# Who rounds the keys and queries, and when the first maxima are split: a macaron block on one core

## The chip, the core and the metric

The kernel runs on one core of a Trainium2 chip. The metric is the device time of one execution in microseconds (us). TensorE multiplies matrices, VectorE (DVE in the profile), ScalarE (ACT) and GpSimd (POOL) work on tiles of 128 partitions, and SyncE (SP) issues most of the transfers. The engines run beside each other and are ordered only by semaphores. SBUF is the memory on the core; PSUM, where TensorE writes its results, has eight banks of 2 KB in each partition.

## The reference

The input is x, 4 x 1024 tokens of width 128, in float32. Three residual steps follow, the first and the last alike:

```
x = x + 0.5 * ffn(layernorm(x))        # layer 0
x = x + retention(layernorm(x))
x = x + 0.5 * ffn(layernorm(x))        # layer 1, the same weights

ffn(x):
    h = layernorm(x) * g1 + b1
    q, k, v = h @ Wq, h @ Wk, h @ Wv                # 16 heads of width 8
    x = x + softmax(q @ k.T / sqrt(8)) @ v @ Wo      # for each batch and head, 1024 x 1024 scores
    m = layernorm(x) * g2 + b2
    best two of 8 experts for each token, weights from softmax(m @ Wg)
    x + weighted sum of gelu(m @ W1[e] + b1[e]) @ W2[e] + b2[e] over those two
```

The change lies in the attention of both layers, where keys and queries are made ready.

## The kernel before

**Work and order.** A layer runs `project`, `attend` and `mix`; between the layers stands `retain`. The tokens are cut into 8 chunks of 512. The 64 pairs of batch and head are cut into 16 groups of four heads, and `attend` walks over g = -1, 0, ..., 15. In stage g the engines weigh group g (scores, exponentials, sums with v) and beside it find the row maxima of group g + 1. Each stage has 16 steps s. The stage g = -1 has no scores yet: it finds the maxima of group 0, and beside them chunks 2 to 7 are projected.

**Parts of bf16.** Keys and queries are float32, but the scores are made of bf16 products. So each key and query is split into three bf16 parts: the value rounded, what is left rounded again, and what is left of that. ScalarE copies k or q of a chunk from its PSUM bank to `raw[a]` (line 730; a = 0 for k, 1 for q; one buffer for each, so chunk c's copy waits until chunk c - 1 is split). Then `parts` (lines 375 to 378) makes the three parts in four steps: cast, subtract, cast, subtract. For chunks 0 and 1 VectorE runs it in `project`, for chunks 2 to 7 GpSimd in `split_chunk`. The parts lie in `part_sb[a]`, which has room for two chunks (half c % 2). SyncE writes each to DRAM (`write_parts`, line 393), and a group's rows come back as stacks (`load_stacks`, line 410, 24 transfers for a group). A chunk may only overwrite its half of `part_sb` when the writes of the chunks before its pair have landed: the semaphore `part_written`.

**Jobs beside the maxima.** `asides` puts the jobs in the steps of g = -1: turn (transpose the normed tokens, TensorE line 1411, copied by ScalarE line 722), k and q (line 1440, copied line 730), v (line 1446, copied line 733). Chunks 2 and 3 stand in step 0; chunk 4 in steps 1 to 4 (turn, k, q, v, one a step), chunk 5 in 5 to 8, chunk 6 in 9 to 12, chunk 7 in 13 to 15, its v in group 0. Job "nm" of group 0's first half stands in step 12, ahead of v6. All these jobs and all scores go in one order through a ring of three PSUM banks: TensorE may begin a job only when ScalarE has copied the one three places ahead of it (`s_slot`). The order is turn4, k4, q4, v4, turn5, k5, q5, v5, turn6, k6, q6, nm, v6, turn7, k7, q7. So turn5 waits for k4, and v6 for k6.

**Maxima.** In each step `top` makes scores for two banks twice (line 1522) and VectorE reduces them (line 979): two reductions a step, 32 a group, through two pairs of banks. Behind step 8's first reduction VectorE combines the first half's maxima (`both_halves`, line 987), and GpSimd splits them into bf16 parts (`split_max`, lines 545 to 548). TensorE turns them (line 1491), ScalarE copies them (line 760), and SyncE writes them to DRAM and loads them under the queries (`stack_max`, lines 418 and 423). The scores of a half (line 1508) wait for that, in steps 0 and 8.

**Queues in g = -1.** GpSimd splits chunks 2 to 5, then the first half's maxima of group 0, then chunks 6 and 7; in stage 0 the second half's maxima follow. SyncE loads the stacks of groups 0 and 1, writes chunks 2 to 5, stacks group 0's first maxima, writes chunks 6 and 7; in layer 0 alone it then issues six clears (`clear_rows`, line 451). In stage 0 it loads group 2's stacks and only then stacks group 0's second maxima.

Of the kernel before, what the change touches and what calls it, by code (L numbers as in the profile page):

```python
# [23 lines left out]
ALU = mybir.AluOpType  # L24
ACT = mybir.ActivationFunctionType
# [10 lines left out]
CHUNKS = TILES // 4  # L36
# [89 lines left out]
def mixed_batch(g):  # L126

    return g // 4 - 1 if g >= 4 else None
# [52 lines left out]
def s_bank(i):  # L181
    return RING[i % len(RING)]
# [38 lines left out]
def macaron(nc, x_in, small_in, w, out):  # L221
    with ExitStack() as ctx:  # L222
        def sb(name, shape, dt=F32):
            return ctx.enter_context(nc.sbuf_tensor(name, shape, dt))

        def sem(name):
            return ctx.enter_context(nc.semaphore(name))
# [3 lines left out]
        qkv = sb("qkv", [P, 3 * TILES * D])  # L231
# [66 lines left out]
        with ExitStack() as phase:  # L298
            def at_(name, shape, dt=F32):
# [9 lines left out]
        part_sb = [qkv[:, 6144 + 1536 * i:7680 + 1536 * i].bitcast(BF16).rearrange("p (a n) -> p a n", a=3)  # L309
                   for i in range(2)]  # L310
        raw = [qkv[:, 9216 + 512 * i:9728 + 512 * i] for i in range(2)]
        left = qkv[:, 10240:10752]
        az = [qkv[:, 10752 + 512 * i:11264 + 512 * i] for i in range(2)]
        y_sb = qkv[:, 0:2 * TILES * D].rearrange("p (k c n) -> p k c n", k=2, c=KT)
        plan = qkv[0:1, 6144:6144 + 9 * MOE_TILES * EXPERTS].rearrange("o (a n) -> o a n", a=9)
# [23 lines left out]
        split_done = [sem("k_split"), sem("q_split")]  # L339
        part_written = sem("part_written")  # L340
# [31 lines left out]
        def parts(eng, chain, room, a, half):  # L372

            dst = [part_sb[a][:, i, half * 512:half * 512 + 512] for i in range(3)]
            chain.link(eng.tensor_copy(dst[0], raw[a]))
            chain.link(eng.tensor_tensor(room, raw[a], dst[0], ALU.subtract))
            chain.link(eng.tensor_copy(dst[1], room))
            return eng.tensor_tensor(dst[2], room, dst[1], ALU.subtract)
# [128 lines left out]
        def _(pool):  # L507
# [4 lines left out]
            chain = Chain(pool, pool_seq, apart)  # L512
            def constant_parts():

                for i in range(2):
                    pool.memset(vst[i][:, :, :, :], 0.0)
                pool.memset(nm[:, :, :].bitcast(F32), 0.0)
                for i in range(3):
                    last = pool.memset(ks[i][:, :, :], 1.0)
                chain.link(last)  # L520
                for i in range(2):
                    last = pool.memset(vst[i][:, :, :, DH:DH + 1], 1.0)
                chain.link(last)
                pool.nop(nofuse=True).then_inc(stacks_clear, 1)
# [11 lines left out]
            def split_max(layer, g, half):  # L536

                G = layer * GROUPS + g
                pool.wait_ge(neg_ready, 2 * G + half + 1)
                if g:  # L540
                    pool.wait_ge(s_filled, S_SLOT[layer, "nm", g - 1, half] + 1)
                col = nm[:, half, 0:48].rearrange("p (h i r t) -> p i h r t", h=2, i=3, r=PAIRS)
                a = negm[:, half, :].rearrange("p (t r h) -> p h r t", h=2, r=PAIRS)
                r = negr[:, half, :].rearrange("p (h r t) -> p h r t", h=2, r=PAIRS)
                chain.link(pool.tensor_copy(col[:, 0], a))  # L545
                chain.link(pool.tensor_tensor(r, a, col[:, 0], ALU.subtract))
                chain.link(pool.tensor_copy(col[:, 1], r))
                pool.tensor_tensor(col[:, 2], r, col[:, 1], ALU.subtract).then_inc(nm_ready, 1)

            def split_chunk(layer, c):  # L550

                for a, name in ((0, "k"), (1, "q")):
                    pool.wait_ge(s_taken, S_SLOT[layer, name, c] + 1)
                    pool.wait_ge(part_written, 32 * (layer * CHUNKS + c // 2 * 2))
                    parts(pool, chain, left, a, c % 2).then_inc(split_done[a], 1)

            def residual(layer, c):

# [86 lines left out]
            def attend(layer):  # L645
                constant_parts()
                pool.wait_ge(norm_ready, 2 * layer + 1)
                pool.memset(carry[:, :], 0.0)
                for g in range(-1, GROUPS):
                    b, gi = mixed_batch(g), g % 4  # L650
                    if g >= 0:
                        split_max(layer, g, 1)
                    if g + 1 < GROUPS:
                        values(layer, g + 1)
                    if b is not None and gi < 2:
                        residual(layer, 2 * b + gi)
                    if b is not None and gi == 3:
                        scatter(layer, b, range(0, KT // 2))
                    if g < 0:
                        for c in range(2, 6):  # L660
                            split_chunk(layer, c)
                    if g + 1 < GROUPS:
                        split_max(layer, g + 1, 0)
                    if g < 0:
                        for c in range(6, CHUNKS):
                            split_chunk(layer, c)
                    if b is not None and gi < 2:
                        norm2(layer, 2 * b + gi)
                    if b is not None and gi == 2:
                        add_before(layer, b)  # L670
                    if b is not None and gi == 3:
                        scatter(layer, b, range(KT // 2, KT))
# [26 lines left out]
        def _(act):  # L699
# [15 lines left out]
            def aside(layer, job):  # L715

                i = S_SLOT[(layer,) + job]
                act.wait_ge(s_filled, i + 1)
                bank = ps[:, s_bank(i), :]
                what = job[0]  # L720
                if what == "turn":
                    act.activation(ah[job[1] % 2], bank, ACT.Identity, scale=cols[:, 0:1],  # L722
                                   bias=cols[:, 1:2]).then_inc(s_taken, 1)
                    if 2 <= job[1] < CHUNKS - 2:
                        normed(layer, job[1] + 2)
                elif what in ("k", "q"):
                    a, c = "kq".index(what), job[1]
                    if layer or c:
                        act.wait_ge(split_done[a], layer * CHUNKS + c)
                    act.activation(raw[a], bank, ACT.Copy).then_inc(s_taken, 1)  # L730
                elif what == "v":
                    b, half = job[1] // 2, job[1] % 2
                    act.activation(values_of[b][:, 4 * half:4 * half + 4, :],
                                   bank.rearrange("p (t n) -> p t n", t=4), ACT.Copy).then_inc(s_taken, 1)
                elif what == "cx":
                    act.activation(cxt[job[1] % 2], bank, ACT.Copy).then_inc(s_taken, 1)
                elif what == "wo":
                    if layer or job[1]:
                        act.wait_ge(x_halved, layer * CHUNKS + job[1])
                    act.activation(wo_out, bank, ACT.Copy).then_inc(s_taken, 1)  # L740
                elif what == "zt":
                    act.activation(mtf[job[1] % 2], bank, ACT.Identity, scale=cols[:, 2:3], bias=cols[:, 3:4]).then_inc(s_taken, 1)
                elif what == "lg":
                    b, half = job[1] // 2, job[1] % 2
                    if layer * BATCH + b:
                        act.wait_ge(lm_ready, layer * BATCH + b)
                    act.activation(gate[:, 0, 4 * half:4 * half + 4, :],
                                   bank[:, 0:4 * EXPERTS].rearrange("p (t e) -> p t e", t=4),
                                   ACT.Copy).then_inc(s_taken, 1)
                elif what == "pre":  # L750
                    act.activation(pos[:, :, :], bank[:, 0:KT * EXPERTS].rearrange("p (t e) -> p t e", t=KT),
                                   ACT.Copy).then_inc(s_taken, 1)
                elif what == "cnt":
                    act.activation(counts[:, :], bank[:, 0:EXPERTS], ACT.Copy).then_inc(s_taken, 1)
                else:
                    g, half = job[1:]
                    G = layer * GROUPS + g
                    if G:
                        act.wait_ge(nm_written, 16 * (2 * G + half - 1))
                    act.activation(nmt[0:48, half, :], bank.bitcast(BF16)[0:48, 0:P], ACT.Copy).then_inc(s_taken, 1)  # L760
# [1037 lines left out]
```

## Time and profile before

| what | us |
|---|---|
| median of 3 runs | 1941.96 |
| lowest and highest | 1939.66, 1943.11 |
| the profiled execution | 1945.23 |
| its span | 1943.4 |
| TensorE busy | 1740.8 (90%) |
| VectorE busy | 1516.4 (78%) |
| ScalarE busy | 1408.1 (72%) |
| GpSimd busy | 623.8 (32%) |

The rows further down are read so: a line of the timeline has the start, the time taken, the engine, the line of the program, the operation, what it writes and reads, and how many instructions were merged; in square brackets the idle time of the engine before it and what the profile takes for its releaser. A wait for several semaphores is put down to one of them, so a releaser that had long been done is not the true one. "SPq" is SyncE issuing transfers, not the transfers themselves.

### The profile page before, as it was taken

To read this page: it belongs to the slowest core of one execution; us is meant where nothing else is said; L and a number is where in the kernel's file an instruction comes from. 1 tells how busy PE (TensorE), PEld (TensorE's weight loads), DVE (VectorE), ACT (ScalarE), POOL (GpSimd) and SP (SyncE) were. 2 spreads that over 40 slices of the span, in tenths; PEclk is the share of its full clock that TensorE was granted. 3 is DMA by queue.
4 is the path that set the end of the run, shared out by engine and by line. 5 is a ranking of instruction groups with operands and counts; after the bars stand their busy time and mean duration, and the time that the engine had idled before them with its cause. 6 is when DMAs were issued, how large, how long until landed. Compare 5 with 4: busy or idle time off the path is not lost. (4 is left out here: it accounts for less than half of the span.)

```text
span 1943.4 us, 41646 instructions
## 1 busy us (share of the span) xinstructions
PE 1740.8 (90%) x15692; PEld 764.2 (39%) x15692; DVE 1516.4 (78%) x2379; ACT 1408.1 (72%) x2773; POOL 623.8 (32%) x964
## 2 busy tenths in 40 slices
PE   3889999999999998998486899999999999998994
PEld 2322223223223235898273222232223223237894
DVE  4979998999999973544555899999998999944444
ACT  4479988888888886443235599988888888895441
POOL 4600023152133304575014500131242152133663
PEclk9889999999999999999697799999999999999997
DMA  3332223210010003675203200100110110015776
GB/s 117 136 120 75 81 98 111 88 46 19 19 40 24 15 3 119 204 243 171 87 0 98 83 19 20 35 19 19 30 30 19 29 47 19 2 34 170 219 245 199
DMA packets 82964, 153.05 MB, mean 79 GB/s; under 512 B 19472, under 2 KB 46608, under 8 KB 82768
## 3 DMA queue, kind: packets, MB, share of 16 engines
q1 hardware_dynamic: 73680, 131.67, 21.4%
q0 software_dynamic: 9088, 18.76, 2.7%
q8 instruction: 123, 2.02, 0.4%
q14 instruction: 73, 0.60, 0.1%
HBM read 93.93 MB, written 56.44 MB: 77 GB/s over the span
## 5 line engine op out<-in xcount | busy, mean ns | idle before, releaser
L979 DVE TENSOR_REDUCE nmax<-ps 128x2 f32<-128x1024 f32 x1024 | 1189.7, 1217 | 107.2 <-PE ps L1522 104.8
L803 ACT ACTIVATE pbuf<-ps 128x512 f32<-128x512 f32 x2048 | 1107.0, 596 | 152.4 <-PE ps L1508 132.8
L1537 PE MATMUL ps<-pbuf,vst 128*32 128x256 f32 x8192 | 655.8, 392 | 17.1 <-ACT ct L780 17.1
L1522 PE MATMUL ps<-ks,qs 48*128 48x512 bf16 x2048 | 400.5, 387 | 35.7 <-DVE nmax L979 26.0
L1508 PE MATMUL ps<-qs,ks 51*128 51x512 bf16 x2048 | 412.8, 389 | 9.5 <-DMA qs<-nm_scratch 7.6
L1537 PEld LDWEIGHTS ps<-pbuf,vst 128*32 128x32 f32 x8192 | 163.5, 108 | 378.4 <-issue 237.4
L545 POOL CAST nm<-negm 128x16 bf16<-128x16 f32 x64 | 13.1, 204 | 805.3 <-DVE negm L987 805.3
L1508 PEld LDWEIGHTS ps<-qs,ks 51*128 51x128 bf16 x2048 | 104.2, 93 | 422.3 <-ACT pbuf L803 357.9
L852 ACT ACTIVATE mh<-ps,wt 128x256 f32<-128x256 f32 x312 | 126.2, 471 | 142.1 <-PE ps L1646 142.1
L641 POOL DMA_INDIRECT y_scratch<-ysb,goes x156 | 151.2, 969 | 84.6 <-DVE ysb L1303 48.6
L612 POOL DMA_INDIRECT rows_scratch<-zn,idx x128 | 124.3, 971 | 105.7 <-DVE idx L1203 56.6
L1646 PE MATMUL ps<-mx,wt 128*128 128x256 f32 x624 | 150.0, 384 | 3.1 <-DVE mx L1285 3.1
L1658 PE MATMUL ps<-wt,mh 128*128 128x128 f32 x1248 | 151.9, 275 | 0.0
L1522 PEld LDWEIGHTS ps<-ks,qs 48*128 48x128 bf16 x2048 | 100.4, 95 | 117.6 <-DVE nmax L979 82.3
L1658 PEld LDWEIGHTS ps<-wt,mh 128*128 128x128 f32 x1248 | 145.7, 192 | 0.1
L1646 PEld LDWEIGHTS ps<-mx,wt 128*128 128x128 f32 x624 | 113.3, 192 | 16.3 <-DVE mx L1285 3.9
L1291 DVE TENSOR_TENSOR my<-ps,wt 128x256 f32<-128x256 f32 x78 | 33.1, 425 | 88.7 <-PE ps L1658 87.4
L1285 DVE TENSOR_SCALAR mx<-ps,small 128x256 f32<-128x256 f32 x78 | 42.4, 543 | 57.7 <-PE ps L1638 57.2
L964 DVE RECIPROCAL rden<-ps 128x16 f32<-128x16 f32 x64 | 16.0, 250 | 60.2 <-PE ps L1411 60.2
L1411 PE MATMUL ps<-small,qkv 128*128 128x128 f32 x128 | 23.2, 310 | 40.7 <-ACT qkv L711 37.1
L730 ACT ACTIVATE qkv<-ps 128x512 f32<-128x512 f32 x32 | 19.1, 596 | 54.2 <-PE ps L1440 31.3
L1440 PE MATMUL ps<-ah,small 128*128 128x512 f32 x64 | 44.5, 807 | 4.0 <-ACT ah L722 4.0
(213 smaller groups left out, 1256.3 us busy)
## 6 DMA issues: line engine op xcount, KB each, us to landing
wt<-in_w SPq DMA_DIRECT2D x78, 578.0 KB
rows_scratch<-wt SPq DMA_DIRECT2D x52, 417.5 KB, 4.5
part_scratch<-qkv SPq DMA_DIRECT2D x32, 384.0 KB, 2.6
ks<-part_scratch SPq DMA_DIRECT2D x384, 32.0 KB
qs<-part_scratch SPq DMA_DIRECT2D x384, 32.0 KB
xt<-rows_scratch SPq DMA_DIRECT2D x78, 130.0 KB
qkv<-y_scratch SPq DMA_DIRECT2D x16, 512.0 KB, 7.0
y_scratch<-ysb,goes POOLq DMA_INDIRECT x156
```

What stands on the lines that cost most here:

```text
L612: pool.indirect_dma_start(rows_dram, bass.IndirectOffsetOnAxis(ap=idx[:, b * KT + t, k:k + 1], axis=0), zn2[:, b % 2, k, t, :], None).then ...
L641: pool.indirect_dma_start(y_dram, bass.IndirectOffsetOnAxis(ap=goes[n % NY][:, h:h + 1], axis=0), ysb[n % NY][:, h, :], None).then_inc(y_s ...
L803: act.activation(pbuf[:, step % 3, u, :], ps[:, s_bank(i), :], ACT.Exp, scale=SCALE).then_inc(s_taken, 1)
L852: act.activation(mh[n % 2][:, f, :], ps[:, 2 + 2 * (n % 2) + f // 2, f % 2 * SLOTS:f % 2 * SLOTS + SLOTS], ACT.Gelu_apprx_tanh, bias=wt[n ...
L979: dve.tensor_reduce(nmax[:, half, kh, 4 * j + 2 * u:4 * j + 2 * u + 2], ps[:, bank:bank + 2, :], AX.X, ALU.max, negate=True).then_inc(max_ ...
L1285: dve.tensor_scalar(mx[n % 2][:, :], ps[:, 2 + 2 * (n % 2), 0:SLOTS], cols[:, 2:3], cols[:, 3:4], ALU.mult, ALU.add).then_inc(mx_ready, 1)
L1440: mm(ps[:, bank, :], wqkv_sb[:, first:first + D], ah[c % 2], start=True, stop=True).then_inc(s_filled, 1)
L1508: mm(ps[:, bank, :], ks[G % 3][rows, u // 2, s % 8 * P:(s % 8 + 1) * P], qs[G % 3][rows, u // 2, s // 8 * 512:s // 8 * 512 + 512], start=True,
L1522: last = mm(ps[:, bank + hb, :], qs[G % 3][rows, pair, first:first + P], ks[G % 3][rows, pair, kh * 512:kh * 512 + 512], start=True, stop= ...
L1537: last = mm(ps[32 * u:32 * u + 32, PV_BANK, cut], vst[G % 2][:, s % 8, u, :], pbuf[:, (G * 16 + s) % 3, u, cut], start=(s % 8 == 0 and par ...
L1646: last = mm(ps[:, 2 + 2 * (n % 2) + f // 2, f % 2 * SLOTS:f % 2 * SLOTS + SLOTS], wt[n % NWT][:, f * P:(f + 1) * P], mx[n % 2][:, :], star ...
L1658: last = mm(ps[:, 6 + n % 2, h * D:(h + 1) * D], mh[n % 2][:, f, h * P:(h + 1) * P], wt[n % NWT][:, FF + f * P:FF + (f + 1) * P], start=(f ...
```

## The change

It has three parts. ScalarE, for k and q of chunks 2 to 7, waits for `part_written` as GpSimd did, writes the first (rounded) part from the bank to `part_sb`, and then copies the bank to `raw[a]` as before. GpSimd's `split_chunk` neither makes the first part nor waits for `part_written`, and has a room `left[a]` for k and for q instead of one. And GpSimd splits the first half's maxima behind chunk 4, not behind chunk 5. SyncE's order is not changed, nor are chunks 0 and 1.

```diff
-        left = qkv[:, 10240:10752]
+        left = [qkv[:, i:i + 512] for i in (10240, 11776)]
...
                 for a, name in ((0, "k"), (1, "q")):
                     pool.wait_ge(s_taken, S_SLOT[layer, name, c] + 1)
-                    pool.wait_ge(part_written, 32 * (layer * CHUNKS + c // 2 * 2))
-                    parts(pool, chain, left, a, c % 2).then_inc(split_done[a], 1)
+                    dst = [part_sb[a][:, i, c % 2 * 512:c % 2 * 512 + 512] for i in range(3)]
+                    chain.link(pool.tensor_tensor(left[a], raw[a], dst[0], ALU.subtract))
+                    chain.link(pool.tensor_copy(dst[1], left[a]))
+                    pool.tensor_tensor(dst[2], left[a], dst[1], ALU.subtract).then_inc(split_done[a], 1)
...
                     if g < 0:
-                        for c in range(2, 6):
+                        for c in range(2, 5):
                             split_chunk(layer, c)
                     if g + 1 < GROUPS:
                         split_max(layer, g + 1, 0)
                     if g < 0:
-                        for c in range(6, CHUNKS):
+                        for c in range(5, CHUNKS):
                             split_chunk(layer, c)
...
                     if layer or c:
                         act.wait_ge(split_done[a], layer * CHUNKS + c)
+                    if c >= 2:
+                        act.wait_ge(part_written, 32 * (layer * CHUNKS + c // 2 * 2))
+                        act.activation(part_sb[a][:, 0, c % 2 * 512:c % 2 * 512 + 512], bank, ACT.Copy)
                     act.activation(raw[a], bank, ACT.Copy).then_inc(s_taken, 1)
```

## Rows read from the trace of the kernel before

**Rows 1.** The page's costliest groups, VectorE's reductions: busy, mean ns, idle before.

```profile
L979 DVE TENSOR_REDUCE nmax<-ps 128x2 f32<-128x1024 f32 x1024 | 1189.7, 1217 | 107.2 <-PE ps L1522 104.8
```

**Rows 2.** The timeline, layer 0, from k4's copy on, across the engines.

```profile
51.93 0.60 ACT L730 ACTIVATE qkv<-ps 128x512 f32<-128x512 f32 x1 [1.95 <-PE ps L1440]
...
53.05 2.76 SPq L393 DMA_DIRECT2D part_scratch<-qkv  x4
...
55.21 12.54 DVE L979 TENSOR_REDUCE nmax<-ps 128x2 f32<-128x1024 f32 x11 [0.38 <-PE ps L1522]
...
57.95 0.66 PE L1411 MATMUL ps<-small,qkv 128*128 128x128 f32 x4
...
58.64 0.78 ACT L722 ACTIVATE ah<-ps,small 128x512 f32<-128x512 f32 x1 [1.53 <-PE ps L1411]
...
59.47 0.61 POOL L375 CAST qkv<-qkv 128x512 bf16<-128x512 f32 x1 [7.40 <-ACT ah L722]
```

**Rows 3.** The timeline, layer 0: GpSimd's steps on k4 and TensorE's k5.

```profile
60.16 1.15 POOL L376 TENSOR_TENSOR qkv<-qkv 128x512 f32<-128x512 f32 x1
60.21 1.13 PE L1440 MATMUL ps<-ah,small 128*128 128x512 f32 x2
...
63.16 0.61 POOL L375 CAST qkv<-qkv 128x512 bf16<-128x512 f32 x1
```

**Rows 4.** The timeline, layer 1: two copies of ScalarE back to back.

```profile
1050.97 0.60 ACT L730 ACTIVATE qkv<-ps 128x512 f32<-128x512 f32 x1 [2.21 <-POOL qkv L378]
1051.46 0.59 ACT L733 ACTIVATE qkv<-ps 128x512 f32<-128x512 f32 x1
```

**Rows 5.** The timeline, layer 0: VectorE's two minima of line 987, GpSimd beside the first.

```profile
67.55 1.16 POOL L376 TENSOR_TENSOR qkv<-qkv 128x512 f32<-128x512 f32 x1
67.67 1.07 DVE L987 TENSOR_TENSOR negm<-nmax 128x16 f32<-128x16 f32 x1
...
88.58 0.16 DVE L987 TENSOR_TENSOR negm<-nmax 128x16 f32<-128x16 f32 x1
```

**Rows 6.** The timeline, layer 0: from GpSimd's first split of maxima to chunk 6.

```profile
74.24 0.20 POOL L545 CAST nm<-negm 128x16 bf16<-128x16 f32 x1
...
75.38 2.36 DVE L979 TENSOR_REDUCE nmax<-ps 128x2 f32<-128x1024 f32 x2 [0.99 <-PE ps L1522]
...
75.78 2.02 PE L1446 MATMUL ps<-small,ah 128*128 128x128 f32 x8
...
76.99 0.61 POOL L375 CAST qkv<-qkv 128x512 bf16<-128x512 f32 x1 [1.69 <-DMA part_scratch<-qkv]
...
78.38 10.28 DVE L979 TENSOR_REDUCE nmax<-ps 128x2 f32<-128x1024 f32 x9 [0.64 <-PE ps L1522]
```

**Rows 7.** The timeline, layer 0: GpSimd's end of q7, and TensorE's stall in group 0.

```profile
90.66 1.15 POOL L378 TENSOR_TENSOR qkv<-qkv 128x512 bf16<-128x512 f32 x1
...
113.55 0.60 PE L1508 MATMUL ps<-qs,ks 51*128 51x512 bf16 x2 [7.55 <-DMA qs<-nm_scratch]
```

**Rows 8.** SyncE's writes of the parts (line 393): from issue to landing.

```profile
DMA to landing us min/median/max: 2.5/2.6/4.7
```

**Rows 9.** The timeline, layer 1, in the same stage and the start of group 0.

```profile
1066.08 0.61 POOL L375 CAST qkv<-qkv 128x512 bf16<-128x512 f32 x1 [7.82 <-DMA part_scratch<-qkv]
...
1092.63 0.60 ACT L730 ACTIVATE qkv<-ps 128x512 f32<-128x512 f32 x1 [3.10 <-PE ps L1508]
...
1099.36 3.49 DVE L979 TENSOR_REDUCE nmax<-ps 128x2 f32<-128x1024 f32 x3 [1.96 <-PE ps L1522]
...
1109.67 10.28 DVE L979 TENSOR_REDUCE nmax<-ps 128x2 f32<-128x1024 f32 x9 [0.67 <-PE ps L1522]
```

**Rows 10.** Windows of 2 us: PE, PEld, DVE, ACT, POOL busy (instructions), clock, DMA share, GB/s.

```profile
68.00:70.00 2.00, 0.27 (x4) 0.08 (x2) 2.00 (x3) 0.76 (x2) 1.86 (x3) 1.00 0.50 171
...
74.00:76.00 2.00, 2.00 (x7) 0.43 (x7) 1.01 (x2) 0.60 (x1) 1.08 (x5) 0.50 0.39 134
...
1104.00:1106.00 2.00, 2.00 (x17) 0.51 (x13) 0.91 (x2) 1.11 (x4) 0.00 (x0) 0.50 0.30 97
```

## The prediction

> **What bounds the kernel now.** I read the page's groups first. The span is mostly attention, and there VectorE's row maxima are the heaviest group: 1024 reductions of 1217 ns [rows 1]. They follow each other at 12.54/11 = 1.14 us [rows 2]. A group has 32 of them, so a stretch in which VectorE idles is time added to the end, unless a later stall takes it up.
>
> The change touches only the stage ahead of group 0 (g = -1) and what hangs on it, once in each layer. So I read that stage in the timeline, layer 0 first. I number group 0's reductions 0 to 31; 6 to 16 are the row of eleven [rows 2], 24 to 31 the first eight of the row of nine, so that the stage's maxima are done at 78.38 + 8 x 1.14 = 87.5 [rows 6]. Two waits in it matter. GpSimd's first split of chunk 4 sat idle for 7.40 us and began at 59.47 [rows 2]; the profile names a ScalarE instruction, but ScalarE had copied k4 at 51.93 to 52.53. What came last was the landing of the four writes of chunks 2 and 3 that SyncE issued from 53.05 to 55.81. And after the first group's split, GpSimd waited 1.69 us more for chunk 5's writes, and began k6 at 76.99 [rows 6].
>
> Layer 0 has a second bound behind the stage. GpSimd ends q7 at 90.66 + 1.15 = 91.81; then SyncE issues the write, six clears, 24 loads of stacks and only then group 0's second maxima, and TensorE stands 7.55 us until 113.55 [rows 7]. It would have gone on at 106.0. So in layer 0 the end of GpSimd's q7 sets the restart, 113.55 - 91.81 = 21.7 us later, all SyncE and DMA. Layer 1 has no clears and no such stall.
>
> **Part by part.**
>
> *GpSimd loses a cast.* From a cast to the next step is 60.16 - 59.47 = 0.69 us; the three steps that stay take 63.16 - 60.16 = 3.00 us [rows 2, 3]. Over the eight parts of chunks 4 to 7 that is 5.5 us less. In chunks 2 and 3 it is hidden: SyncE is issuing loads until 53.05 and writes nothing before. The second room for the difference (`left`) costs nothing: GpSimd's steps run one by one either way.
>
> *ScalarE gains an activation for each part.* The trace shows no copy from a bank to bf16 of this size. Nearest is the f32 copy of the same bank, 0.60 us, two of them 1051.46 - 1050.97 = 0.49 us apart [rows 4]. So a pair takes about 0.49 + 0.60 = 1.1 us; the ends for the added one are 0.2 us (the smallest cast of a tile, on GpSimd [rows 6]) and 0.78 us (the wider form with scale and bias [rows 2]). I take 0.5. The 12 parts of a layer lie where ScalarE mostly waits; only the pairs in the chain below count.
>
> *The wait for the writes moves from GpSimd to ScalarE.* This is the edit that costs. Queued behind ScalarE's k4 are q4, v4 and turn5; TensorE's score ring has three banks, and turn5 is three jobs behind k4, so TensorE can't turn chunk 5, nor reach any later maximum, before k4 is copied. Before, turn5 ran at 57.95 [rows 2]. Now ScalarE starts k4 when the writes have landed, 59.4, and has copied it at 60.5; turn5 runs at 60.6, and reduction 10, which began at 55.21 + 4 x 1.14 = 59.8, begins at about 61.9. ScalarE then does q4 (to 61.7), v4 (62.2), turn5 (63.0); only then k5 can run on TensorE, 1.13 us [rows 3], and reduction 12 starts at 64.5 instead of 62.05. The lag is **2.5 us**.
>
> *The split behind chunk 4.* GpSimd ends q4 at about 60.6 + 2 x 3.0 = 66.7. Before, it went straight on with k5. Now it must first wait for VectorE's minimum (line 987), behind reduction 16, which ends at 67.75 + 2.5 = 70.2. So GpSimd idles nearly 4 us, and k5 and q5 move behind the split. The minimum itself took 1.07 us in the first stage, and 0.16 us at 88.58 [rows 5]: it started inside GpSimd's subtraction from 67.55, and ended with it at 68.7. In the new order GpSimd stands idle there, so I take 0.16: minimum ready at 70.4.
>
> By the Trainium skill (SBUF — State Buffer, section "SBUF: two separate sides"), VectorE with two SBUF inputs and GpSimd share a port pair under an exclusive lock, held for a whole instruction. Rows 5 agree: 1.07 against 0.16 us. By the rule the reorder gives 0.9 us back, as taken; if 1.07 were the minimum's own cost, every lag below would be 0.9 us larger.
>
> *The chain that follows.* The split takes 76.99 - 1.69 - 74.24 = 1.06 us [rows 6]: 71.5. k5 and q5: 2 x 3.0, 77.5. SyncE writes q5, and ScalarE's k6 now waits for its landing. Before, from q5's end to k6's start were 76.99 - 74.24 = 2.7 us; landings have a median of 2.6 and a longest of 4.7 [rows 8]. So k6 starts at 80.2 and is copied at 81.3. v6 is three jobs behind it in the ring, so TensorE stands from about 77 until then. v6 takes 1.1 us (its time at the full clock) to 2.02 [rows 6], the next maximum 0.4 to 0.65. Reduction 24 starts at 82.8, against 78.38 [rows 6]: **4.4 us** late.
>
> *Layer 0's end.* From 82.8 the reductions go at 1.14 again: k7 is ready for GpSimd at about 87.9, and q7 ends at 87.9 + 6.0 = 93.9, 2.1 us after 91.81. The stall's end follows it: restart at 115.7. The 4.4 us of lag are swallowed by it (TensorE would be there at 110.4, and stands 5.3 us). Layer 0 costs +2.1 us at the full clock.
>
> *Layer 1.* The first wait has the same form (7.82 us, chunk 4 begun at 1066.08 [rows 9]). No stall behind swallows the lag, so it counts in full: 4.4 us, and up to 2.0 more if the landing takes 4.7. Against it, ScalarE's q7 waited at 1092.63 for GpSimd's split of q6, and VectorE idled 1.96 us soon after [rows 9]; GpSimd is no longer late there: 1.5 us back. Layer 1: +3 to +5, I take +4.
>
> *The clock.* TensorE was busy only 0.27 of the 2 us from 68 to 70, and in 74 to 76 it is granted 0.50, the lower level of 1.2 GHz; so it is in 1104 to 1106 [rows 10]. At that level VectorE idled 0.99 us behind a q job, before 75.38 [rows 6]. The change adds two idle stretches in a stage, of 2.6 and over 4 us. What that costs is not in the trace; the ends are -3.5 us (a slow stretch in layer 1's group 0 goes, where the 6 reductions from 1099.36 to 1109.67 took 10.3 us instead of 6 x 1.14 = 6.8 [rows 9]) and +8 us (four slow k or q jobs more in each layer). I take +2.
>
> **Sum.** 2.1 + 4 + 2 = +8 us. The profiled execution took 1945.23 us, 3.3 over the median of 1941.96; a difference carries over, so 1941.96 + 8 = **1950.0 us**.
>
> **Rivals.**
> - *The clock turns it.* TensorE's clock falls after both idle stretches in both layers: reductions behind k5, q5, k7 and q7 come 1 us late each. 1942 + 6 + 8 = 1956. For it: the slow stretch at 74 follows a pause [rows 10]. Against: the pause at the landing is short.
> - *Hardly any cost.* Layer 0's stall swallows all but 2.1, layer 1 costs 3, and its slow stretch in group 0 is gone (-3.5): 1943.6. For it: that stretch comes in one layer and not in the other, so it hangs on timing. Against: it needs luck in one layer only.
> - *Faster.* GpSimd's q7 decides, and it comes sooner by its shorter steps. In before it ends 91.81 - 87.5 = 4.3 us behind the last reduction; with three steps and no arrears 1.9. That takes 2.4 us off layer 0's stall and 1.96 + 0.9 off layer 1: 1942 - 5 = 1937. It decides from the point where ScalarE's two waits for landings hold nobody, that is if chunks 2 and 3 had landed before turn5's 57.95. The row of 59.47 speaks against it: SyncE's issues before it don't move.
> - *The waits are as said, but the ring isn't:* if TensorE ran past turn5, only ScalarE would be late, and the answer is the rival before. The code's ring is fixed, so I give it nothing of its own.
>
> **Chances.** Forecast 0.58, clock 0.17, hardly any cost 0.17, faster 0.08. A measurement of this kernel tells about 0.2% (3.9 us) from nothing: faster is 0.09 (its rival and a tail), within 0.2% 0.13, slower 0.78. The forecast's own range is 1946 to 1954; to leave out 2 in 10 at most I reach to 1942 and 1957.
>
> **What would show it.** ScalarE's first bf16 copy of k4 waits some 7 us and starts near 59.4; VectorE idles about 2 us before reduction 10; GpSimd waits about 4 us before its first split of maxima, and the minimum there takes 0.16 us; ScalarE's k6 waits until after 80, TensorE stands some 4 us before v6 and VectorE as long before reduction 24; layer 0's restart moves from 113.55 to some 116. I am wrong if k4 is copied before 57, if reduction 24 starts by 79, or if group 0's second half in layer 0 starts before 113.5.

## The result, and the profile after

| | before | after |
|---|---|---|
| median | 1942.88 us (6 runs) | 1957.12 us (6 runs, 1951.37 to 1964.13) |
| ratio | | 1.0076, 95% interval 1.0061 to 1.0091 |
| the profiled execution, and its span | 1945.23, 1943.4 | 1954.01, 1952.2 |

The medians differ by 14.2 us; by the ratio the change costs 14.8 us (11.9 to 17.7). The forecast was 1950.0 with a range to 1957.0: the right way, by the right waits, and too small.

VectorE's reductions take what they took, and it idles 6.7 us more in front of them [rows 1]:

```profile
L984 DVE TENSOR_REDUCE nmax<-ps 128x2 f32<-128x1024 f32 x1024 | 1189.7, 1216 | 113.9 <-PE ps L1527 111.2
```

The first wait, in the timeline of layer 0, answers to [rows 2]. TensorE's and VectorE's lines are 5 higher than before, ScalarE's rounding is line 734:

```profile
59.10 0.60 ACT L734 ACTIVATE qkv<-ps 128x512 bf16<-128x512 f32 x1 [9.27 <-DMA part_scratch<-qkv]
59.59 0.59 ACT L735 ACTIVATE qkv<-ps 128x512 f32<-128x512 f32 x1
...
60.33 0.63 PE L1416 MATMUL ps<-small,qkv 128*128 128x128 f32 x4 [2.45 <-ACT qkv L735]
...
61.32 2.35 DVE L984 TENSOR_REDUCE nmax<-ps 128x2 f32<-128x1024 f32 x2 [1.62 <-PE ps L1527]
...
62.36 2.08 PE L1445 MATMUL ps<-ah,small 128*128 128x512 f32 x2 [0.87 <-ACT ah L724]
...
65.02 2.35 DVE L984 TENSOR_REDUCE nmax<-ps 128x2 f32<-128x1024 f32 x2 [1.35 <-PE ps L1527]
```

ScalarE rounds k4 at 59.10, when the writes have landed; turn5 moves from 57.95 to 60.33 and reduction 10 from 59.8 to 61.32, 0.6 us sooner than forecast. The added activation takes 0.60 us, and a pair starts 0.49 us apart, as taken. New is k5: it runs 2.08 us and not 1.13 [rows 3], VectorE idles 1.35 us behind it, and the way from reduction 10 to 12 takes 3.7 us where 2.6 was forecast.

The second wait, against [rows 5, 6]:

```profile
71.39 0.16 DVE L992 TENSOR_TENSOR negm<-nmax 128x16 f32<-128x16 f32 x1
...
71.62 0.20 POOL L545 CAST nm<-negm 128x16 bf16<-128x16 f32 x1 [5.28 <-DVE negm L992]
...
77.56 1.15 POOL L557 TENSOR_TENSOR qkv<-qkv 128x512 bf16<-128x512 f32 x1
...
81.39 0.60 ACT L734 ACTIVATE qkv<-ps 128x512 bf16<-128x512 f32 x1 [9.19 <-DMA part_scratch<-qkv]
...
82.52 2.08 PE L1451 MATMUL ps<-small,ah 128*128 128x128 f32 x8 [4.70 <-ACT qkv L735]
...
85.18 4.62 DVE L984 TENSOR_REDUCE nmax<-ps 128x2 f32<-128x1024 f32 x4 [5.71 <-PE ps L1527]
...
88.14 2.07 PE L1445 MATMUL ps<-ah,small 128*128 128x512 f32 x2
...
90.79 5.81 DVE L984 TENSOR_REDUCE nmax<-ps 128x2 f32<-128x1024 f32 x5 [0.99 <-PE ps L1527]
```

GpSimd stands 5.28 us in front of the minimum; q5 is split at 78.71 and landed by 81.39, 2.68 us later; TensorE waits 4.70 us in front of v6 and VectorE 5.71 in front of reduction 24. v6, and k7 behind it at 88.14, run at 2.08 and 2.07 us, and VectorE idles 0.99 us once more before reduction 28.

Layer 0's end, against [rows 7]:

```profile
96.33 1.15 POOL L557 TENSOR_TENSOR qkv<-qkv 128x512 bf16<-128x512 f32 x1
...
117.68 0.39 PE L1513 MATMUL ps<-qs,ks 51*128 51x512 bf16 x2 [0.83 <-DMA qs<-nm_scratch]
```

q7 is split at 97.48, 5.7 us later than before, and TensorE goes on 4.1 us later than before. It had stood only 0.83 us and not 7.55, so the steps behind the stall ran at full pace here. In two further profiles of the same kernel TensorE stood 3.93 and 5.26 us. Over four profiles each, q7's end moved from 91.9 to 97.7 and the restart from 113.2 to 119.0: both 5.8 us, so the restart does follow q7.

Layer 1, against [rows 9]:

```profile
1093.41 4.62 DVE L984 TENSOR_REDUCE nmax<-ps 128x2 f32<-128x1024 f32 x4 [5.71 <-PE ps L1527]
...
1108.62 3.49 DVE L984 TENSOR_REDUCE nmax<-ps 128x2 f32<-128x1024 f32 x3 [1.74 <-PE ps L1527]
```

The wait in front of reduction 24 is the same as in layer 0.

And the clock, in windows of 4 us, columns as in [rows 10]: 0.50, the lower level, behind both waits.

```profile
62.00:66.00 4.00, 3.64 (x7) 1.14 (x8) 2.65 (x3) 2.92 (x7) 3.77 (x5) 0.50 0.29 98
...
86.00:90.00 4.00, 3.56 (x9) 0.92 (x7) 3.80 (x4) 0.78 (x1) 2.49 (x3) 0.50 0.41 138
```

### The profile page after: what moved, and what is told of

It is laid out like the page before. It is cut to its first block and busy times, and to the rows that moved or that the text cites. A ratio compares the mean times of both kernels' runs of the same rounds, so it can differ in the third digit from the quotient of the medians.

```text
span 1952.2 us, 41622 instructions
## 1 busy us (share of the span) xinstructions
PE 1751.0 (90%) x15692; PEld 770.5 (39%) x15692; DVE 1515.8 (78%) x2379; ACT 1418.3 (73%) x2797; POOL 609.4 (31%) x940
## 5 line engine op out<-in xcount | busy, mean ns | idle before, releaser
L1445 PE MATMUL ps<-ah,small 128*128 128x512 f32 x64 | 49.9, 896 | 5.4 <-ACT ah L724 5.4
L734 ACT ACTIVATE qkv<-ps 128x512 bf16<-128x512 f32 x24 | 14.3, 598 | 53.5 <-DMA part_scratch<-qkv 37.6
```

Source lines behind the costliest of these rows:

```text
L1445: mm(ps[:, bank, :], wqkv_sb[:, first:first + D], ah[c % 2], start=True, stop=True).then_inc(s_filled, 1)
```

## The experiments

Times are differences from the kernel before on the same chip, worked out from the ratio and its interval.

| kernel | ratio | us against before |
|---|---|---|
| the change (first timing) | 1.0076 | +14.8 (+11.9 to +17.7) |
| the change, timed twice more | 1.0083, 1.0077 | +16 (+11 to +21), +15 (+10 to +20) |
| ScalarE's part alone | 1.0021 | +4.1 (+1.4 to +6.8) |
| GpSimd's order alone | 1.0050 | +9.7 (+6.0 to +13.4) |
| the same again | 1.0035 | +6.8 (+4.3 to +9.3) |
| the change with room | 0.9970 | -5.8 (-8.4 to -3.1) |
| room, old order | 0.9992 | -1.6 (-3.7 to +0.8) |
| the change, waits filled | 1.0064 | +12.4 (+9.5 to +15.3) |
| the change in layer 0 alone | 1.0022 | +4.3 (+1.6 to +7.0) |
| the change in layer 1 alone | 1.0046 | +8.9 (+5.6 to +12.0) |
| SyncE's queue alone | 0.9977 | -4.5 (-6.6 to -2.3) |
| the change and SyncE's queue | 1.0055 | +10.7 (+7.4 to +14.2) |
| the change, room and SyncE's queue | 0.9954 | -8.9 (-12.0 to -5.8) |

**ScalarE's part alone.** The order goes back:

```diff
-                        for c in range(2, 5):
+                        for c in range(2, 6):
...
-                        for c in range(5, CHUNKS):
+                        for c in range(6, CHUNKS):
```

> Only ScalarE's part of the change: it rounds from the bank and waits for the landings; GpSimd splits the first maxima behind chunk 5, as before. Theory (the waits cost): the first wait stays, k4 is copied at 59 to 60 and VectorE idles about 2 us before reduction 10. The second goes: k5 and q5 need not stand behind the maxima, q5 is split by about 72.5, its writes have landed by 75, and k6 is copied before TensorE wants v6 at about 77. So the last reduction comes 3 to 5 us late in each layer instead of 7; total +3 to +7 us over before, about 1948. Rival (the 24 added activations cost by themselves, in ScalarE's queue or at the banks): the whole +14 us stays, 1957.

Measured +4.1 us. The first wait is still there, the second hidden. Its timeline in layer 0:

```profile
76.28 0.60 ACT L734 ACTIVATE qkv<-ps 128x512 bf16<-128x512 f32 x1 [4.71 <-DMA part_scratch<-qkv]
...
77.50 3.48 DVE L984 TENSOR_REDUCE nmax<-ps 128x2 f32<-128x1024 f32 x3 [0.84 <-PE ps L1527]
```

k6 is copied before TensorE wants v6; the 5.7 us in front of reduction 24 are gone. The activations by themselves don't cost 14 us. The profile doesn't show the +4.1: its two attention stretches (table below) are no longer than the kernel before's, and its execution was one of the faster of the twelve (1944.55, median 1947.94).

**GpSimd's order alone**, twice: the kernel before with the two ranges of the change.

> Only GpSimd's order: it splits the first maxima behind chunk 4, still makes all three parts itself and still waits for the landings. Theory: no ScalarE wait at k4. GpSimd ends q4 at 66.9, waits 1 us for the minimum at 67.9, splits until 69.1, k5 and q5 end at 76.5, chunk 6 starts when they have landed, 79.2, against 76.99, and q7 ends at 94, 2.2 us later than before. Layer 0's restart moves from 113.6 to 115.8, layer 1 loses up to 2 us at the start of group 0: +2 to +4 us, about 1946. Rival (the activations cost by themselves): the order is harmless, within 1 us of before.

> GpSimd's new order alone, unchanged, timed and profiled again, because +9 us was over the +2 to +4 that the waits account for. Theory (late splits of q6 hold ScalarE's q7 and the first exponentials, and a slow clock comes with it): again +7 to +10 over before, with VectorE idle 2 to 3 us around reductions 33 and 34 in both layers, which the kernel before has at 1 to 2. Rival (the first timing was a high draw): +2 to +4.

Measured +9.7 and +6.8 us, over my +2 to +4. The steps are as expected. From layer 0 of the first:

```profile
68.30 0.20 POOL L545 CAST nm<-negm 128x16 bf16<-128x16 f32 x1 [1.21 <-DVE negm L987]
...
79.47 0.61 POOL L375 CAST qkv<-qkv 128x512 bf16<-128x512 f32 x1 [2.73 <-DMA part_scratch<-qkv]
...
87.00 0.60 ACT L730 ACTIVATE qkv<-ps 128x512 f32<-128x512 f32 x1 [3.10 <-POOL qkv L378]
...
90.64 1.23 DVE L979 TENSOR_REDUCE nmax<-ps 128x2 f32<-128x1024 f32 x1 [1.24 <-PE ps L1522]
...
93.73 3.49 DVE L979 TENSOR_REDUCE nmax<-ps 128x2 f32<-128x1024 f32 x3 [1.87 <-PE ps L1522]
```

Chunk 6 begins 2.5 us late. Then ScalarE's q7 waits for q6's split until 87.00, the first exponentials queue behind it, and VectorE idles before reductions 33 and 34; I had priced q7's end, not this. Both timings are on the theory's side, so the order costs by itself. Its profiles explain a part only: their attention stretches are 2.8 us longer than before's, the +2 to +4 of the first forecast, and profiles of the kernel before have idle times of 1.9 us before reductions 33 and 34 too. What makes up the rest of the 7 to 10 us is open. That +4 and +7 to +10 add up to nearly the change's +14.8 doesn't explain the change either: its largest wait, 5.7 us before reduction 24, is in neither run. It needs both parts: ScalarE waits for the landing, and the new order makes that landing late.

**The change with room.** A second pair of part buffers in columns that the attention's result fills later, with a semaphore for each pair, and a wait where the result is first written:

```diff
+        part_b = [qkv[:, 1536 * i:1536 + 1536 * i].bitcast(BF16).rearrange("p (a n) -> p a n", a=3)
+                  for i in (0, 1)]
+        def part_of(a, c):
+            return (part_sb, part_b)[c // 2 % 2][a]
...
-                        act.wait_ge(part_written, 32 * (layer * CHUNKS + c // 2 * 2))
-                        act.activation(part_sb[a][:, 0, ...
+                        if layer or c >= 4:
+                            act.wait_ge(part_written[c // 2 % 2], 64 * (2 * layer + c // 4))
+                        act.activation(part_of(a, c)[:, 0, ...
```

> The whole change, with all its activations and its order, but with a second pair of buffers for the parts, in columns that hold the attention's result later on. Chunks 2, 3, 6 and 7 use it, so ScalarE waits for writes that landed long before, never for those just issued. Theory: both of ScalarE's waits go; k4 is copied at 52, reduction 24 starts within 1 us of before's 78.4, GpSimd ends q7 some 2 us sooner than 91.8, and the time falls to 1936 to 1941, below before. Rival (activations): it stays at 1955 to 1957, since each of them is still there.

Measured -5.8 us: some 20 us under the change, with every one of its activations. In its layer 0:

```profile
52.30 0.60 ACT L741 ACTIVATE qkv<-ps 128x512 bf16<-128x512 f32 x1 [1.95 <-PE ps L1454]
...
68.49 0.20 POOL L551 CAST nm<-negm 128x16 bf16<-128x16 f32 x1 [8.94 <-DVE negm L1001]
...
72.81 9.14 DVE L993 TENSOR_REDUCE nmax<-ps 128x2 f32<-128x1024 f32 x8 [0.99 <-PE ps L1536]
```

GpSimd idles even longer in front of the minimum, 8.94 us, and it costs nothing: no landing stands behind it. The row of eight runs through reduction 24 (20 to 27) without a pause. So the waits for the landings are the cost, and the rival of the activations falls.

**Room, old order**: the same, with the ranges of before.

> The kernel with the second pair of buffers, and GpSimd's split of the first maxima behind chunk 5 as in before. Theory: as the run with the new order, within 1.5 us of it, 1936 to 1941: without the landing behind it nothing hangs on where the maxima are split, because VectorE's pace decides when q6 to q7 can be made. Rival (the order itself costs, by GpSimd's idle time in front of the minimum): this one is 2 to 4 us faster than the one with the new order.

Measured -1.6 us, 4 us behind the new order, against the rival and outside the theory's 1.5 us. In its profile the first minimum took 0.98 us beside GpSimd's split, with the new order 0.16; that is 0.8 us a layer. The rest I can't place: their attention stretches (below) differ by 1.3 us in all.

**The change, waits filled:**

```diff
+            def fill(layer, times):
+                stack = ks[layer * GROUPS % 3]
+                for _ in range(times):
+                    mm(ps[:, PV_BANK, :], stack[0:MAX_ROW, 0, 0:P], stack[0:MAX_ROW, 0, 0:512], start=True, stop=True)
...
+                            if g < 0 and job in (("turn", 5), ("v", 6)):
+                                fill(layer, 6 if job[0] == "turn" else 18)
                             aside(layer, job)
```

> The changed kernel, with products that nobody reads put where TensorE stands: 6 bf16 products of 512 columns ahead of turn5 and 18 ahead of v6, into the bank that the stage doesn't use. The waits stay as they are (k4 copied at 60, k6 at 82), but TensorE is busy in them. Theory (the waits cost some 6 us, and the lower clock that follows them the rest of the +14): the stretches at 0.50 behind both waits go, k5, q5, v6, k7 and q7 take half as long, reduction 24 starts near 82.8 to 83.5 instead of 85.2, and the time falls by 4 to 8 us, to 1950 to 1954. Rival (the clock falls and rises by itself, whatever TensorE does in the stage): no difference beyond 2 us from the changed kernel's 1957 to 1959. The fillers themselves cost at most 1 us if they overrun a wait.

Measured +12.4 us; its interval overlaps the change's, so the time decides nothing. The profile says more. Its windows:

```profile
62.00:66.00 4.00, 3.13 (x12) 0.97 (x13) 2.36 (x2) 3.39 (x8) 3.85 (x4) 0.73 0.04 16
...
88.00:92.00 4.00, 2.79 (x11) 0.88 (x10) 4.00 (x4) 1.84 (x3) 2.45 (x4) 1.00 0.52 175
```

And TensorE's lines, the fillers at 58.71 and 79.32:

```profile
58.71 1.46 PE L1559 MATMUL ps<-ks 48*128 48x512 bf16 x6
...
61.89 0.63 PE L1416 MATMUL ps<-small,qkv 128*128 128x128 f32 x4 [1.72 <-ACT qkv L735]
...
79.32 4.06 PE L1559 MATMUL ps<-ks 48*128 48x512 bf16 x18
...
84.10 1.88 PE L1451 MATMUL ps<-small,ah 128*128 128x128 f32 x8 [0.72 <-ACT qkv L735]
...
89.30 1.13 PE L1445 MATMUL ps<-ah,small 128*128 128x512 f32 x2
```

With the second wait filled but for 0.72 us, v6 still ran slow (1.88 us), but from 88 to 92 the clock is back at 1.00 where the change has 0.50, k7 takes 1.13 us, and no pause stands before reduction 28 (0.99 us in the change). The first wait wasn't filled: six products took 1.46 us, TensorE stood another 1.72, and k5 and q5 took 2.08 us each. In layer 1, where it stood 0.57 us there, they took 1.87 and 1.55. So work in a wait shortens the slow stretch behind it; that it prevents one isn't shown.

**The kernels before and after, profiled again.** How far does one profile carry?

> The kernel before, unchanged, profiled once more. It gives the scatter of its stretches from one execution to the next. Theory (the attention's stretches repeat, the rest scatters): both attention stretches within 1 us of the first profile's 698.6 and 694.2 us, the experts' stretches up to 4 us apart. Rival (the first stage itself scatters, with TensorE's clock): the attention stretches differ by more than 2 us between profiles of one kernel.

> The same once more: a third profile of the kernel before, with the same two answers to tell apart.

> The changed kernel, unchanged, profiled once more. In its first profile layer 0's attention took 700.3 us and layer 1's 697.9, +5.4 over before in the two together, while the timed difference is +14. Theory (its first stage scatters, and the first profile was a lucky one; that execution was also among the fastest): here the two together are +8 to +14 over before. Rival (the rest is lost outside the attention): the attention's stretches repeat within 1 us, and the rest shows in the experts' stretches.

> The same once more: a third profile of the changed kernel, with the same two answers to tell apart.

I take a layer's attention stretch from VectorE's `shift` in `project` to GpSimd's last split of maxima (us):

```
                 layer 0   layer 1   all the rest of the execution
before           698.6     694.2     552.5
before, again    697.0     690.5     561.3
before, again    697.9     694.4     557.4
after            700.3     697.9     555.9
after, again     703.8     697.1     555.3
after, again     703.7     700.5     556.5
layer 0 alone    704.5     694.4     557.5
layer 1 alone    697.6     701.0     557.9
room             696.1     689.3     557.0
room, old order  697.1     689.5     554.7
waits filled     701.3     694.8     559.1
queue alone      687.8     689.2     554.7
change + queue   699.3     698.0     557.3
ScalarE alone    697.2     690.8     556.6
order alone      700.6     694.2     558.0
order, again     699.2     694.1     557.9
room + queue     685.8     686.8     560.8
```

Both theories hold in part: the attention stretches of one kernel scatter by 1.6 to 3.9 us, and the rest, which the change doesn't touch, by 9. The first profile of after was a low draw in layer 0.

**One layer at a time**, by `layer == 0` or `layer == 1` around each of the change's parts:

> The change in layer 0 alone; layer 1 as before. In three profiles of the changed kernel its attention took 4.8 us more in layer 0 (mean of three, against the mean of before) and 5.5 more in layer 1, 10.3 in all, while the timed difference is +14. Theory A (the profiles show it all; layer 0's stall swallows a part of the lag as they show): +4 to +6 us. Theory B (in executions without a profile layer 0's stall is shorter, so that it swallows less of the lag): +7 to +11 us here.

> The change in layer 1 alone; layer 0 as before. Layer 1 has no stall behind its first stage. Theory A and theory B alike: +4.5 to +7 us. With the run of layer 0 alone the two should add up to the +14 of the whole; if both give 5, the rest of the +14 is a joint effect that neither theory has.

Measured +4.3 and +8.9 us, 13.2 together: no joint effect shows. Layer 0 looks the cheaper one, as theory A says, since its stall swallows part of the lag; but the two intervals meet, and in the stretches the two layers cost about the same. Layer 1's 8.9 is over the 4.5 to 7 of either theory, though its interval begins at 5.6.

**SyncE's queue.** What is the stall of layer 0 worth, in the kernel before, with the change, and with the change and its room?

```diff
                 for g in range(-1, GROUPS):
+                    if g == 0:
+                        stack_max(layer, g, 1)
+                        if layer == 0:
+                            clear_rows(range(0, CLEARS // 8))
                     if g + 2 < GROUPS:
                         load_stacks(layer, g + 2)
-                    if g >= 0:
+                    if g > 0:
                         stack_max(layer, g, 1)
...
-                    if layer == 0 and g < 7:
+                    if layer == 0 and 0 <= g < 7:
```

> The kernel before, with SyncE's queue reordered alone: in stage 0 it first stacks group 0's second maxima, then issues the six clears (layer 0 only) and then loads group 2's stacks. Theory (layer 0's restart at 113.6 is SyncE's issue time behind q7's split): the second maxima are stacked by about 100, TensorE doesn't stop at step 8, the 7.5 us stall goes and with it the slow steps behind it: -7 to -10 us, 1934 to 1937. Rival (the transfers are late for another reason, the queue's traffic): the stall stays above 4 us and the time within 3 us of before.

> The change in both layers, with SyncE's reordered queue, so that layer 0 has no stall behind the first stage. Against the run with the reordered queue alone (-4.5 us from before when timed, though its profile shows 10 us less attention in layer 0) the lag then counts in full in both layers. Theory A: that difference is +15 to +18 us, since the stall swallowed 4 or 5 us of layer 0's lag; so +10 to +13 over before. Theory B: it is what it was without the reordering, about +14, and +9 to +10 over before; in its profile layer 0's attention is then still some 10 us longer than with the queue alone.

> The whole change with the second pair of buffers, and SyncE's queue reordered too. Theory: both gains add up, -5 from the room and -7 to -10 from the stall: 1929 to 1933, below both kernels. Rival (they share a part, since without the stall the lag of the first stage counts in full): 1933 to 1937.

The queue alone gives -4.5 us, half of what I expected. Its profile, layer 0:

```profile
95.66 0.32 SPq L418 DMA_DIRECT2D nm_scratch<-nmt  x1
...
103.66 6.04 SPq L410 DMA_DIRECT2D ks<-part_scratch  x12
```

```profile
90.67 17.06 DVE L983 TENSOR_REDUCE nmax<-ps 128x2 f32<-128x1024 f32 x15 [1.26 <-PE ps L1526]
...
107.73 8.00 DVE L983 TENSOR_REDUCE nmax<-ps 128x2 f32<-128x1024 f32 x7
```

The second maxima go out at 95.66, not at 108.99, and the reductions run through step 8. The stall is gone, and layer 0's attention is 10 us shorter in this profile. When timed only 4.5 us of it show; the profiled execution was the fastest of its twelve, 1931.66 against a median of 1936.67, so the profile flatters the kernel. With the change on top, the difference to the queue alone is 10.7 + 4.5 = 15.2 us, in theory A's 15 to 18, but the intervals of the two timings reach theory B's 14 as well, and layer 0's stretch is 11.5 us longer than with the queue alone, as B said. These runs don't tell the two apart. Room and queue together give the fastest kernel, 1933.15 us, -8.9, below both; -5.8 and -4.5 would add up to -10.3, which the interval holds.

## Why the prediction was wrong

- *GpSimd's cast, 0.69 us, and ScalarE's pair, 1.1 us:* right (0.60 and 0.49 apart).
- *The wait at k4, 2.5 us:* right in kind and place. Reduction 12 began at 65.0 where 64.5 was forecast, but two errors met there: reduction 10 came 0.6 us sooner than forecast, and the slow k5 took 1.1 us back.
- *The split behind chunk 4:* right. GpSimd stood 5.28 us (nearly 4 forecast), the minimum took 0.16 us and was ready at 71.55 for 70.4. In the old order this first minimum began inside one of GpSimd's steps in every profile, ended 0.03 us behind it, and took 0.24 to 1.07 us, by how late it had begun; so the 0.9 us given back was the upper end of what there was to gain. This waiting agrees with the Trainium skill, SBUF — State Buffer, "SBUF: two separate sides": VectorE, with two SBUF inputs, and GpSimd share a pair of ports into SBUF, and the later one waits.
- *The chain to v6:* its waits right to 0.1 us (landing 2.68 for 2.7, pair 1.1), yet reduction 24 came at 85.18 and not at 82.8.
- *Layer 0's end, +2.1:* the mechanism right, the size not. q7 was split 5.7 us late, and the stretch lost 5.3 (means 703.1 with the change, from four profiles, and 697.8 without, from four).
- *Layer 1, +4:* 5.7 (699.1 against 693.4, from four profiles each). The 1.5 us that it was to get back came: VectorE's idle time before reductions 33 and 34 fell from 3.3 to 1.1 us on average.
- *The clock, +2:* **the step that failed.** The term was mis-sized, and both sizes above are short by it. All terms but the clock made 6.1; the stretches lost 11.0, which leaves about 5 for what ran at 0.50. That is a remainder: the kernel with its waits filled, meant to measure it alone, didn't separate it. But in layer 0 its places can be added up against the forecast's own steps: 1.1 us from reduction 10 to 12 (k5 at 2.08 us for 1.13), 0.6 from there to the minimum (q5 as slow), 1.2 from k6's copy to reduction 24 (v6 at 2.08 for 1.1), 1.2 from there to q7's end (k7 at 2.07). That is 4.1 us; less the 0.6 that reduction 10 was early, it is about the 3.6 by which q7's end (97.5 for 93.9) missed. The +2 was meant for both layers.
- *The rival that came true.* I had written the clock down as a rival at 0.17 (1956), with every pause followed by slow jobs, and argued that the first pause was too short. It was not too short: in all ten layers with the change that were profiled without fillers, TensorE stood 1.4 to 2.7 us before turn5, and k5, v6 and k7 took 2.07 to 2.08 us each. Of eight layers without the change k5 was slow in one, v6 in three, k7 in one.
- The timed executions point the same way. Their mean granted clock was 0.959 over fourteen with the change, and 0.965 over seven of the kernel before. With two levels, that is some 160 and 137 us at the lower one, about 23 us more in the two layers. ScalarE's part alone spent 12 us more there than before, the order alone 21 and 14, the change with room 8 less. This goes with the times; how much of it is cause it doesn't tell, since the low clock comes behind the waits.
- The last 4 us (14.8 timed, 11 in the stretches) are in no stretch of the profiles. The three profiled executions with the change are only 9.1 us slower on average than the three before, so the choice of executions may account for this gap; with a rest that scatters by 9 us and an interval that begins at 11.9, it stays open.

The range ended at 1957.0, 0.1 us short. It should have been centred nearer the rival.

## What to carry to other kernels

A wait moved to another engine must be priced by what is queued behind it there: GpSimd's 7.4 us in front of k4 cost nothing, the same landing in ScalarE's queue stopped TensorE through a ring of three banks. The cure was room, not order: with a second pair of buffers the same change gained 6 us. And where a change stops TensorE in a stage, look in the profile at what ran behind stops of that length, and price the jobs behind the new one at the lower clock too: here stops of 1.4 us already had slow jobs behind them.

## What the runs showed of the hardware

- One minimum of 128x16 on VectorE took 0.16 us with GpSimd idle. Begun inside GpSimd's subtraction of 1.15 us it took 0.24 to 1.10 us, and ended 0.03 us behind it (in two cases behind GpSimd's next step); the reductions from PSUM took 1.17 to 1.23 us whatever GpSimd did.
- Stops of TensorE of 1.4 to 2.7 us, and of 4.7 to 5.0 us, were followed by jobs at 0.50 in ten layers of ten (k5 and v6, 2.07 to 2.08 us). Products that nobody reads, 4.06 us of them in the longer stop, left v6 slow (1.88 us) but had the granted clock at 1.00 in 88 to 92 us, where it was 0.50 without them.
- Three profiles of one kernel differ by up to 3.9 us in an attention stretch and 9 us outside; a single profile can't carry a difference of a few us.
